# Decay attention: values stand in the array, sums come out turned, denominators travel as rows

## The edit

In `across_chunks` and `within_chunk` the operands change places: the state and the values are loaded into the array, queries and weighted scores pass. The sums of two heads come out turned, 64 rows each, in one buffer `OB` with two halves used in turn, and the second product is added to the first in place. The queries are multiplied by their decay beforehand (`query_decay` on ScalarE, `decay_queries` on VectorE), in the 14 steps that carry a state in. The denominators become rows: one-column products from the state's and a column of ones. Small transfers spread these rows over partitions, VectorE takes reciprocals, and further transfers store them and load them back to all partitions for `divide`. `outputs_turn` and `yt_copy` go. The last step takes its reciprocals on VectorE and spreads them by TensorE. The diff, cut to its core:

```diff
 # sync queue: the loads of LQ, and with them
+                for t in range(NT - 1):
+                    sp.wait_ge(sums_out, t * 4 + 4)
+                    for j in range(4):
+                        sp.dma_start(rd[32 * j:32 * j + 32, :], OS[32 * j:32 * j + 1, t % 2, 2]
+                                     .rearrange("o i (x f) -> o (i x) f", f=H)).then_inc(den_spread, 16)
+                    if t + 2 < NT:
+                        rows_in(t + 2)
+                    sp.wait_ge(rd_ready, t + 1)
+                    if t:
+                        sp.wait_ge(rb_loaded, 32 * t)
+                    sp.dma_start(RR.rearrange("(p f) -> p f", f=H), rd[:]).then_inc(rd_stored, 16)
+                    sp.wait_ge(rd_stored, 16 * (t + 1))
+                    if t:
+                        sp.wait_ge(yt_ready, t)
+                    for a in range(2):
+                        src = RR.rearrange("(r a n) -> a r n", r=2, a=2)[a]
+                        sp.dma_start(RB[64 * a:64 * a + 64].rearrange("p r i n -> p r (i n)"),
+                                     src.partition_broadcast(64)).then_inc(rb_loaded, 16)
 # TensorE
                 def across_chunks(t, b, i):
-                    if i or from_(t, 1):
-                        pe.wait_ge(comb_done, t * 4 + i)
-                    if from_(t, 1) and i % 2 == 0:
+                    if not crossing(t):          # t % 8 == 0
+                        return
+                    if t * 4 + i >= 2:
+                        pe.wait_ge(sums_out, t * 4 + i - 1)
+                    pe.wait_ge(qe_done, crossed(t) // 2 + 1 + i // 2)
+                    if i % 2 == 0:
                         pe.wait_ge(supd_done, t * 2 + (i // 2 - 1))
-                    for j in range(2):
-                        hp = 2 * i + j
-                        last = nc.tensor.matmul(OX[:, 2 * j * VW:2 * (j + 1) * VW], QT[:, b, hp, :],
-                                                S[:, hp].rearrange("p h v -> p (h v)"), start=True, stop=True)
+                    for r in range(2):
+                        hp = 2 * i + r
+                        nc.tensor.matmul(OB[:, i % 2, r * P:(r + 1) * P], S[:, hp, 1:1 + P], QE[:, hp], start=(r == 0),
+                                         stop=False)
+                    for j in range(4):
+                        hp, z = 2 * i + j // 2, (0, 2 * VW - 1)[j % 2]
+                        last = nc.tensor.matmul(OB[32 * j:32 * j + 1, i % 2, SUMS:SUMS + DEN], S[:, hp, z:z + 1], QE[:, hp],
+                                                start=False, stop=False)
                     last.then_inc(inter_done, 1)

                 def within_chunk(t, b, i):
+                    if not crossing(t) and t * 4 + i >= 2:
+                        pe.wait_ge(sums_out, t * 4 + i - 1)
                     pe.wait_ge(w_done, t * 4 + (i + 1))
+                    for r in range(2):
+                        for a in range(2):
+                            nc.tensor.matmul(OB[64 * a:64 * a + 64, i % 2, r * P:(r + 1) * P],
+                                             V1[:, b, 4 * i + 2 * r + a, 1:1 + DH], WB[:, i % 2, a, r],
+                                             start=(r == 0 and not crossing(t)), stop=False)
                     for j in range(4):
-                        h = 4 * i + j
-                        last = nc.tensor.matmul(OI[:, j * VW:(j + 1) * VW], WB[:, i % 2, j % 2, j // 2], V1[:, b, h, :],
-                                                start=True, stop=True)
+                        last = nc.tensor.matmul(OB[32 * j:32 * j + 1, i % 2, SUMS:SUMS + DEN], ones[:, 0:1],
+                                                WB[:, i % 2, j % 2, j // 2], start=False, stop=True)
                     last.then_inc(intra_done, 1)
 # ScalarE
+                def query_decay(n, b, a):
...
+                    q = slice(64 * a, 64 * a + 64)
+                    nc.scalar.activation(EQ[q], LQ[q, b].rearrange("p (k a) n -> p k a n", a=2)[:, :, a], ACT.Exp)\
+                      .then_inc(eq_done, 1)
...
                     exp_decay(t, b, 2)
-                    for c in range(2):
-                        if not last:
-                            v_copy(n, nb, c)
-                        if not first:
-                            yt_copy(t - 1, c)
+                    if not last:
+                        query_decay(n, nb, 0)
+                        v_copy(n, nb, 0)
+                        v_copy(n, nb, 1)
+                        query_decay(n, nb, 1)
 # GpSimd: divide moves from behind mask(t, 1) to behind mask(t, 3), and
                 def divide(t, b):
-                    pool.wait_ge(rd_ready, t + 1)
-                    if from_(t, 1):
-                        pool.wait_ge(yt_done, t * 2)
-                    nc.gpsimd.tensor_tensor(YN[:].rearrange("p (h v) -> p h v", v=DH), O[:, b, :, 0:DH],
-                                            rd[:].unsqueeze(2).to_broadcast([P, H, DH]), ALU.mult).then_inc(yn_done, 1)
+                    pool.wait_ge(rb_loaded, 32 * (t + 1))
+                    if t:
+                        pool.wait_ge(wo_done, t)
+                    nc.gpsimd.tensor_tensor(YTS[:].rearrange("p (i r) n -> p r i n", r=2),
+                                            OS[:, b, 0:2], RB[:], ALU.mult).then_inc(yt_ready, 1)
 # VectorE: reciprocals(t - 1) now stands after elu_keys(n) of step t, and
+                def decay_queries(n):
...
+                    for c in range(2):
+                        dve.wait_ge(elu_done, n * 4 + 3 + c)
+                        nc.vector.tensor_tensor(QE[:, 4 * c:4 * c + 4], QT[:, n % 2, 4 * c:4 * c + 4], EQ[:, 4 * c:4 * c + 4],
+                                                ALU.mult).then_inc(qe_done, 1)
-                def combine(t, b, i):
+                def take_sums(t, b, i):
...
+                    nc.vector.tensor_copy(OS[:, b, :, i], OB[:, i % 2, 0:SUMS + DEN].rearrange("p (r n) -> p r n", n=P)).then_inc(sums_out, 1)
...
-                    combine(t, b, 3)
-                    reciprocals(t, b)
+                    take_sums(t, b, 3)
                     if not last:
                         weigh(n, 0)
+                        decay_queries(n)
```

More of the change, by code:

```diff
@@ L1469, in _, with decay_attention @@
                       .then_inc(summed, 1)
-def decay_attention(nc, X, ident, weights, LR, norm):
+def decay_attention(nc, X, ident, weights, LR, RR, norm):
     NT, CPS, D, H, DH = 16, 8, 128, 16, 64
@@ L1493, in decay_attention @@
         ones = sb("ones", [P, P])
-        la, L, nL, eL, wk = (sb(n, [P, NT, H]) for n in ("la", "L", "nL", "eL", "wk"))
+        la, L, nL, wk = (sb(n, [P, NT, H]) for n in ("la", "L", "nL", "wk"))
         dec = sb("dec", [P, NT, HP])
-        S = sb("S", [P, HP, 2, VW])
-        V1 = sb("V1", [P, 2, H, VW])
+        S = sb("S", [P, HP, 2 * VW])
+        V1 = sb("V1", [P, 2, H, VW + 1])
         xc = sb("xc", [P, 2, P])
@@ L1505, in decay_attention @@
         KS = sb("KS", [P, 2, H * DH])
-        SD = sb("SD", [P, HP, 2, VW])
+        SD = sb("SD", [P, HP, 2 * VW])
         DM = sb("DM", [P, 4, 2, 2, P])
         WB = sb("WB", [P, 2, 2, 2, P])
-        ox = sb("ox", [P, 4, VW])
-        O = sb("O", [P, 2, H, VW])
-        zz, mz, ez, lz, rem = (O[:].rearrange("p b h v -> p (b h v)")[:, m * NT * H:(m + 1) * NT * H]
+        EQ, QE = sb("EQ", [P, HP, P]), sb("QE", [P, HP, P])
+        SUMS, DEN = 2 * P, P
+        OS = sb("OS", [P, 2, 3, 4, P])
+        zz, mz, ez, lz, rem = (OS[:].rearrange("p b r i n -> p (b r i n)")[:, m * NT * H:(m + 1) * NT * H]
                                .rearrange("p (t h) -> p t h", h=H) for m in range(5))
-        rd = sb("rd", [P, H])
-        YN = sb("YN", [P, H * DH])
+        rd, RB = sb("rd", [P, H]), sb("RB", [P, 2, 4, P])
+        rl, sel = sb("rl", [P, P]), sb("sel", [P, 2, P])
         YTS = sb("YTS", [P, HP, P])
+        YTL = EQ
         def psum(name, shape):
@@ L1522, in decay_attention @@
         PA, AT = psum("PA", [P, 2, 512]), psum("AT", [P, 2, 512])
-        OI, OX = psum("OI", [P, 512]), psum("OX", [P, 512])
+        OB = psum("OB", [P, 2, 512])
         TR, SU = psum("TR", [P, 4, P]), psum("SU", [P, 512])
-        names = ("xc_ready", "proj_done", "elu_done", "v_done", "exp_done", "yt_done", "yt_copied", "kt_done",
+        names = ("xc_ready", "proj_done", "elu_done", "v_done", "exp_done", "eq_done", "qe_done", "kt_done",
                  "kt_copied", "at_done", "expd_done", "neg_done", "w_done", "inter_done", "intra_done",
-                 "ox_ready", "comb_done", "rd_step", "rd_ready", "yn_done", "wo_done", "x_added", "su_done", "ks_done",
+                 "sums_out", "rd_step", "rd_ready", "yt_ready", "rl_step", "wo_done", "x_added", "su_done", "ks_done",
                  "sd_done", "supd_done", "masked", "stats_done", "moments_done")
-        (xc_ready, proj_done, elu_done, v_done, exp_done, yt_done, yt_copied, kt_done,
+        (xc_ready, proj_done, elu_done, v_done, exp_done, eq_done, qe_done, kt_done,
```

(181 more changed lines are left out.)

6 lines of the change are left out of this document (1 added, 5 removed).

## What the kernel has to compute

```python
q = elu(x @ Wq) + 1;  k = elu(x @ Wk) + 1;  v = x @ Wv
a = sigmoid(x @ Wa + ba + 2.0)              # one decay per token and head
def step((S, z), (q, k, v, a)):             # along the 1024 tokens
    S = a * S + outer(k, v)
    z = a * z + k
    return (S, z), (q @ S) / (q @ z + 1e-6)
x = x + concat_heads(out) @ Wo
```

## Baseline

| what | value |
|---|---|
| median of 3 runs | 1164.26 us (1163.63 to 1165.43) |
| the profiled execution | 1165.92 us, span 1164.2 us |
| mean granted clock of TensorE | 0.927 |
| busy over the span: TensorE, VectorE, ScalarE, GpSimd | 88%, 65%, 64%, 38% |
| first state product of the decay stage, last addition into x | 685.3 us, 998.30 us |

### One profiled run, no edit

How to read it: one execution, slowest core, us unless ns; L and a number is a source line. 1 busy time by engine, 2 the same in 40 slices (tenths; PEclk the granted TensorE clock), 3 DMA queues, 4 the chain that set the end, 5 groups by cost and what they waited for, 6 DMA issues and landing times. The chain is left out here.

```text
span 1164.2 us, 26070 instructions
## 1 busy us (share of the span) xinstructions
PE 1022.5 (88%) x9844; PEld 702.7 (60%) x9844; DVE 754.4 (65%) x1503; ACT 740.0 (64%) x1479; POOL 438.6 (38%) x579
## 2 busy tenths in 40 slices
PE   5889999999999899659998379999999999679993
PEld 2233333333333335559998347887878787569993
DVE  7788999998999978762332534656565665633333
ACT  5558888888888776215664366676766665236663
POOL 3741122112211221416764024445454453246751
PEclk9879999999999999859999578999999999669997
DMA  2332111111111102431111212011101110111113
GB/s 64 113 110 84 30 53 32 30 30 47 38 29 30 29 2 77 151 107 46 49 47 32 73 77 73 37 74 38 73 38 73 38 73 1 37 28 48 49 42 122
DMA packets 40033, 64.92 MB, mean 56 GB/s; under 512 B 10024, under 2 KB 21032, under 8 KB 37864
## 3 DMA queue, kind: packets, MB, share of 16 engines
q1 hardware_dynamic: 33048, 50.54, 13.5%
q0 software_dynamic: 4992, 10.23, 3.4%
q10 hardware_dynamic: 1872, 2.49, 0.6%
HBM read 48.12 MB, written 14.68 MB: 54 GB/s over the span
## 5 line engine op out<-in xcount | busy, mean ns | idle before, releaser
L814 ACT ACTIVATE PB<-S 128x512 f32<-128x512 f32 x576 | 308.4, 600 | 68.2 <-PE S L619 63.4
L920 DVE TENSOR_REDUCE mx<-S 128x2 f32<-128x1024 f32 (+1 forms) x192 | 207.9, 1128 | 12.6 <-PE S L605 12.5
L882 POOL TENSOR_SCALAR_AFFINE_SELECT PB<-PB 128x512 f32<-128x512 f32 x128 | 79.2, 637 | 309.5 <-ACT PB L814 309.3
L654 PE MATMUL PV<-PB,VP 128*32 128x256 f32 (+2 forms) x2432 | 178.0, 379 | 0.0
L1444 DVE TENSOR_TENSOR m_hs<-m_gs,m_UP 128x512 f32<-128x512 f32 x78 | 53.6, 687 | 158.8 <-ACT m_gs L1319 156.7
L619 PE MATMUL S<-W 50*128 50x512 bf16 (+3 forms) x768 | 124.9, 329 | 9.7 <-ACT PB L814 9.6
L605 PE MATMUL S<-W 48*128 48x512 bf16 (+3 forms) x640 | 94.3, 326 | 13.4 <-DVE mx L916 4.9
L1188 POOL DMA_INDIRECT m_xs<-xn_rows,m_source x78 | 75.6, 969 | 73.7 <-DVE m_source L1419 50.5
L1325 ACT ACTIVATE m_wgu<-W 128x1024 f32 x78 | 82.6, 1058 | 30.1 <-DVE m_etab L1424 29.0
L1194 POOL DMA_INDIRECT yd_rows<-m_ys,m_target x78 | 76.8, 984 | 61.8 <-DVE m_ys L1451 61.8
L654 PEld LDWEIGHTS PV<-PB,VP 128*32 128x32 f32 x2432 | 51.6, 108 | 69.8 <-issue 61.1
(11 more groups left out here) (279 smaller groups left out, 1971.7 us busy)
## 6 DMA issues: line engine op xcount, KB each, us to landing
d_LQ<-l_rows SPq DMA_DIRECT2D x16, 1024.0 KB, 4.7
W<-qk_parts SPq DMA_DIRECT2D x210, 32.0 KB
qk_parts<-OT SPq DMA_DIRECT2D x24, 256.0 KB, 3.1
W<-qk_parts SPq DMA_DIRECT2D x30, 96.0 KB
W<-in_L_ffn_w_gate SPq DMA_DIRECT2D x1, 2048.0 KB, 9.6
W<-in_L_ffn_w_up SPq DMA_DIRECT2D x1, 2048.0 KB, 14.5
xn_rows<-m_XN SPq DMA_DIRECT2D x8, 256.0 KB, 3.0
m_GB<-yd_rows SPq DMA_DIRECT2D x8, 256.0 KB, 5.5
```

The source lines that it names most:

```text
L654: ins = nc.tensor.matmul(PV[32 * u:32 * u + 32, shift + col:shift + end], VP[:, g, kb, u // 2, :], PB[:, slot, col:end], start=(kb == 0 an ...
L814: nc.scalar.activation(PB[:, j % NPB, :], S2[:, j % 3, :], ACT.Exp, scale=SC).then_inc(exp_done, 1)
L882: nc.gpsimd.affine_select(out=tri, in_=tri, compare_op=ALU.is_ge, fill=0.0, base=0, pattern=[[0, U], [1, P]], channel_multiplier=-1).then_ ...
L920: nc.vector.reduce_max(mx[:, g % 2, c, :, heads[0], qb], S1[:, b, :, 0:w], AX.X)\
```

## On the chip

Change in run time: +1.9%.

The changed kernel takes 1186.4 us (1183.94 to 1189.17, 8 runs) against 1164.84 us: 1.019 times as long, interval 1.0176 to 1.0204. The profiled execution took 1184.64 us.

The account below looks back on a forecast made before the run. TensorE was taken as the bound, busy 18.84 of 19.00 us per step. Steps of 19.8 us against 18.9 add 12 us over 14 steps, the end comes some 5 us earlier: +7 us, 1171 us, range 1148 to 1200.

Parts of the forecast that it names:

- the size of a step: Decay stage's steady part: a step becomes 19.8 us against 18.9, +12 us over the 14 steps that cross a chunk.
- The wait for the decayed queries: Before TensorE's state product: it now needs decayed queries, made on VectorE behind the weighting; 6.5 us from the query half.
- The rest of the loop: TensorE, from a step's first state product: 14.0 us lose transposes and a short wait, gain three longer slots: 13.3 us.
- The output transposes: On TensorE: the eight transposes of the outputs are removed, 1.26 us per step.
- The short wait: In the other 14.0 us of TensorE's loop: a wait of 0.3 us goes.
- each of the three slots: On TensorE: a slot comes to 1.7 to 2.0 us, about 0.3 us more with the changes of shape.
- The transfers "should stay hidden": The denominators' transfers in the loop: they have most of a step and should stay hidden.
- The end of the stage: End of the decay stage: the last addition, at 998.30 us before the change, comes some 5 us earlier.
- The way to faster, 1151 us: Cheap one-column products, earlier ScalarE and GpSimd, no wait: 0.5 us less per step, shorter end; faster had chance 0.32.
- the range's top: 1200 us, for one-column products on TensorE that run one after another or late denominators.

## Review

### Why the prediction had the direction and missed the size

The forecast was 7 us more (1171 in a range of 1148 to 1200); 21.6 us more were measured. The main cause of the slowdown is the order on VectorE: the decayed queries, which the state product now needs, stand behind the weighting that waits for the mask. With that order alone turned round the kernel took 1172.1 us instead of 1186.4, so 14.3 of the 21.6 us are in it. The prediction had this mechanism and its direction. The late reciprocals are worth 4.6 us (1181.8 us when the division does not wait for them). With both away, and GpSimd's mask first, 1166.5 us are left, 1.0022 times the kernel before. What failed is the size of a step: 19.8 us were forecast, against 18.9 before. In the traces the thirteen full steps, from one addition into x to the next, went from 247.0 to 267.8 us, from 19.0 to 20.6 us each. Term by term:

- **The wait for the decayed queries: nearly right.** The forecast was 6.5 us from the end of the first query half (the first part of the next step's query projection) to the next step's first state product. In the run whose division does not wait for reciprocals it took 6.77 us (807.02 to 813.79 us), in a late step of the changed kernel, one in which the reciprocals came 1.8 us late, 7.61 us (806.10 to 813.71).
- **The rest of the loop: the term that was mis-sized.** The forecast was that TensorE's 14.0 us, from its first state product of a step to the first query half, shrink to 13.3. They were 13.9 (786.33 to 800.23 us) and became 13.8 (792.32 to 806.10). The output transposes were to give 1.26 us; leaving them out shortened the stretch between two slots by 0.98 us (792.60 to 796.66 before, 799.04 to 802.12 after). The short wait went as forecast. But each of the three slots (four heads each, from the state product to the next scores) in that part of the loop grew by 0.40 us, from 1.38 to 1.78 (the first without its wait), where 0.3 were taken; that gives 1.2 us back. So an ordinary step became 20.55 us and not 19.8. Where the division does not wait for reciprocals, all but two steps have that length, and the thirteen together take 17.3 us more than before, where the forecast was 12 over 14 steps. The slot before, and then after:

```profile
791.22 0.61 PE L1665 MATMUL d_OX<-d_S,d_QT 128*128 128x130 f32 x4
...
792.60 0.71 PE L1653 MATMUL d_AT<-d_QT,d_KT 64*128 64x128 f32 x8
```

```profile
797.26 0.61 PE L1699 MATMUL d_OB<-d_QE,d_S 128*128 128x128 f32 x4
...
799.04 0.71 PE L1685 MATMUL d_AT<-d_QT,d_KT 64*128 64x128 f32 x8
```

- **The transfers "should stay hidden": wrong.** Their time was put at nothing because they have most of a step; the chain is nearly as long as a step. In the step shown in the profile after, the sums leave at 788.83 us and the division starts at 807.95. The sync queue stands 7.4 us a step in the mean until the reciprocals are made, because VectorE comes to them late in its queue (74.3 us in ten steps). Then follow one store, a wait for its landing, and a load to all partitions of 3.6 to 4.8 us. In a late step GpSimd waited 1.79 us to divide, and the mask stood behind it. The Trainium skill, "DMA: Bandwidth & Descriptors", in the section on the anatomy of one DMA, gives about 2 us of fixed cost for a transfer that GpSimd issues, most of it until the landing is confirmed. These come from the sync queue; the trace agrees in size, with 1.4 to 3.1 us from issue to landing for the small ones.
- **The end of the stage: half right.** The forecast was 5 us less; from the addition into x of the last step but two to that of the last it fell from 21.3 to 19.1 us, 2.3 us less. The last step's four reciprocals over 128x128 elements take 0.95 us each where one over 128x16 took 0.25; that they are what is missing of the 5 us is not shown. The additions, before and then after:

```profile
976.96 0.28 DVE L1989 TENSOR_TENSOR X<-X,d_SU 128x128 f32<-128x128 f32 x1
```

```profile
998.04 0.27 DVE L2064 TENSOR_TENSOR X<-X,d_SU 128x128 f32<-128x128 f32 x1
...
1017.09 0.29 DVE L2064 TENSOR_TENSOR X<-X,d_SU 128x128 f32<-128x128 f32 x1 [1.74 <-PE d_SU L1671]
```

- **The way to faster, 1151 us:** it supposed that the wait vanishes and the one-column products cost little. With the waits away the time was 1166.5 us, and 1145.5 without these products, so their cost decides whether the turned sums pay.

That the forecast's range held the measured 1186.4 us owes nothing to its sum: the range's top stood for one-column products that run one after another, which they did not, or for late denominators, which account for 4.6 us.

### What to carry to other kernels

When an operand gets a new producer, look at what stands ahead of that producer in its engine's queue: 1.3 us of work, placed behind an operation that waits 0.9 to 2.2 us for another engine, cost 14 us here over 14 steps, and two exchanged lines gave it back. Where a column of ones gave sums for nothing, as one more moving column, count what the sums cost as products of their own (0.65 us per slot) before counting what the new layout saves. The time of a transfer that must come back within a loop is the sum of its stages from the moment its data are made, and what queues behind its consumer pays too.

### What the runs showed of the hardware

Four one-column products of 128 moving columns took 0.33 us from their start to that of the next group (797.79 to 798.12 us), the change of shape included, where four full 128x128 products took 0.90 us (805.04 to 805.94), or 0.22 each. So they run side by side, and four together take about as long as one and a half full products. The Trainium skill, "TensorEngine Tiling (Array Packing)", Key Properties, says that tiles work independently and that changing the tiling mode drains the engine. The trace agrees with the first by this number. For the second it shows idle times of 0.17 to 0.22 us on the weight loads at such changes, put down to "issue"; no run isolates them, and 0.24 us of the same kind stand before loads of unchanged shape between products of 512 columns. A row from the kernel after:

```profile
798.12 0.42 PEld L1713 LDWEIGHTS d_OB<-d_WB,d_V 128*64 128x64 f32 x8 [0.22 <-issue]
```
